# A recurrent-block kernel on eight cores: 96 columns of lead, narrower first chunks, fillers ahead of the input, and new instruction orders

## The chip, the cores and the metric

One Trainium2 chip, eight NeuronCores, one launch. Every core runs the same program on its own data; no core talks to another. The time is device microseconds of the slowest core. A batch row of 1024 tokens is shared by two cores: the even core takes the first part, the odd core the second.

## The reference, cut to what matters

```python
x = L0_attn_x                                   # (4, 1024, 128)
xn = layernorm(x)
s = attn(xn, Wqkv, Wout)                        # "block branch": 16 heads of 8, causal inside blocks of 32
g = silu(ffn(xn, wqkv, q_scale, ..., w2, b2))   # "main branch": two layers, below
return x + s * g

def layer(x, ...):                              # DEPTH = 2
    h = shift_token(x)                          # second half of the features from one token earlier
    q, k, v = split(h @ wqkv)                   # 8 heads of 64
    q, k = rotary_xpos(l2norm(q) * qs, l2norm(k) * ksc)
    o = local_attention(q, k, v)                # window 64: own window and the one before
    x = x + o @ wo
    h = layernorm(shift_token(x)) * lg + lb
    a, gate = split(h @ w1 + b1)                # 2 x 341
    return x + (a * gelu(gate)) @ w2 + b2
```

Each token depends on the 66 tokens ahead of it in each layer, so a core that starts in the middle of a row computes 132 tokens (HALO) whose results are not its own.

## The kernel before, in words

A core holds 640 tokens as columns (features on the 128 partitions), in five tiles of 128. Work that runs by column (layer norm, feed-forward, gate) goes by three chunks of 256, 256 and 128 columns, CHUNKS. Work of the local attention goes by tile; a number i from 0 to 9 is a tile of the first layer (0 to 4) or the second (5 to 9). The even core starts at token 0, the odd one at token 384.

Five engines run each its own list of steps, written out by hand: PE_STEPS, ACT_STEPS, DVE_STEPS, POOL_STEPS, and the DMA issues of the sync engine in code order. An engine takes its steps strictly in that order and waits at each for semaphores. `take(bank, ...)` makes TensorE wait until the readers of what a PSUM bank held before are done; the banks come from the tables B_*.

The steps that the text speaks of:

- start: `n_centre`, `n_square`, `n_variance`, `n_logarithm`, `n_inverse`, `n_scale` make the normalised input X of a chunk; `n_shift` shifts it into R; `input_high` and `input_low` split it for the three-pass projections (lsplit). `wqkv_high` and `wqkv_low` split the weights the same way. `warm` is a filler: a 128x128 product of a constant with itself whose result nobody reads.
- main branch: `q_project`, `k_project`, `v_project` (three products of 512 columns each); `q_sum`, `k_sum`, `q_multiply`, `k_multiply` on VectorE; `q_add`, `k_add`, `q_scale`, `k_scale` on GpSimd; `q_turn`, `k_turn` (transposes); `scores`, `maxima`, `subtract`, `p_turn`, `exps`, `values`, `normalise`, `o_turn`, `output`, `x_add`. Then by chunk the feed-forward: `f_centre`, `f_variance`, `f_scale`, six products in three `f_ups`, gelu in `f_gate`, `f_hidden`, three products in `f_down`, `f_add`. `f_bias` is 12 one-column products for each layer.
- block branch: `a_project` (four for a chunk), `a_multiply`, `a_rotate`, `a_expand`, `a_scores`, `a_maxima`, `a_subtract`, `a_turn`, `a_exps`, `a_values`, `a_spread`, `a_output`, `a_normalise`, `a_out_turn`, `a_out_project`, by tile.

An f32 product stands in the trace as two passes, an f32r or bf16 product and a transpose as one; counts such as x12 are passes.

## Time and profile before

| | us |
|---|---|
| median of 3 runs (range) | 154.06 (153.99 to 154.13) |
| the profiled execution | 154.22 |
| its span, core 5, the slowest | 152.4 |
| spans of the eight cores | 149.3 to 152.4 |

The span goes from the first to the last instruction of a core; the profiled execution's time is 1.82 us over it. The page gives busy times and, in 40 equal slices of the span, the clock that TensorE was granted (9 is full speed, 2.4 GHz; 5 is half, 1.2 GHz). The stages of the table by stretches are cut at four marks: the arrival of the input, the first projection, the fall of the clock, and `scores:0`, the first scores of the main branch.

### The profile page before, as it was taken

Reading aid. Unit: us, or ns where it says so; the run is one execution under the profiler, and the core shown is the slowest. Engines: PE = TensorE matmul, PEld = TensorE weight load, DVE = VectorE, ACT = ScalarE, POOL = GpSimd, SP = SyncE. Lnnn points to the kernel's source line nnn. Section 1 sums busy time; section 2 is a strip of 40 time slices with the busy share of each in tenths; the row PEclk is TensorE's granted clock in tenths of the full one; section 3 lists DMA queues with packets and bytes.
Section 4 is the critical chain, followed back from the end, with each engine's and each line's share of the span. In section 5 each row is a group of like instructions: output and inputs, shape, how many; then the busy total and the mean of one; then the engine's idle time right before and its main releaser. Section 6 shows DMA issues by size and latency. Waiting matters only on the chain.

```text
span 152.4 us, 4815 instructions; the slowest of 8 cores (149.3 to 152.4 us)
## 1 busy us (share of the span) xinstructions
PE 140.4 (92%) x1809; PEld 116.4 (76%) x1809; DVE 122.4 (80%) x256; ACT 92.8 (61%) x201; POOL 62.5 (41%) x67
## 2 busy tenths in 40 slices
PE   0799799989999999999999989999999999999980
PEld 0798578867888887877788876888988888887860
DVE  3238999988689899767999999999986797466684
ACT  3263868744589344685756855968636964437940
...
PEclk9999999955999999999999999999999999999997
...
DMA packets 5734, 8.74 MB, mean 57 GB/s; under 512 B 656, under 2 KB 2832, under 8 KB 5712
## 3 DMA queue, kind: packets, MB, share of 16 engines
...
HBM read 5.58 MB, written 0.33 MB: 39 GB/s over the span
## 4 chain that ended last, share of the span: by engine, by line
PE 71%; DVE 4%; issue 2%; ACT 1%; DVEq 0%
PE ps L443 54%; PE ps L452 17%; DVE lsplit L966 1%; DVE R L1067 1%; DVE smax L1010 0%; DVE ksin L1002 0%; DVE prob L1019 0%; DVE A_OUT L1081 0%; DVE kcos L1004 0%; ACT A_OUT L762 0%; DVE R L1041 0%; DVE x_in L1083 0%; ACT tanh L859 0%; DVE A_OUT L1076 0%; DVEq L331 0%
## 5 line engine op out<-in xcount | busy, mean ns | idle before, releaser
L443 PE MATMUL ps<-wqkv,lsplit 128*128 128x512 f32 x90 | 27.9, 441 | 0.7 <-DVE lsplit L971 0.5
L443 PEld LDWEIGHTS ps<-wqkv,lsplit 128*128 128x128 f32 x90 | 16.9, 203 | 5.1 <-issue 1.4
L1157 POOL TENSOR_TENSOR kr<-kcos,ksin 128x512 f32<-128x512 f32 x10 | 13.2, 1317 | 14.8 <-DVE kcos L1004 13.2
L1150 POOL TENSOR_TENSOR qr<-qr,rnorm 128x512 f32<-128x512 f32 x10 | 10.6, 1062 | 10.0 <-ACT rnorm L791 9.9
L443 PE MATMUL ps<-fx,w 128*128 128x256 f32 (+3 forms) x72 | 14.7, 350 | 0.0
L1010 DVE TENSOR_REDUCE smax<-ps 128x4 f32<-128x512 f32 x20 | 12.8, 683 | 2.3 <-PE ps L443 2.2
L822 ACT ACTIVATE pT<-ps 128x512 f32<-128x512 f32 x20 | 11.0, 600 | 5.5 <-PE ps L452 5.5
L1145 POOL TENSOR_TENSOR qr<-qcos,qsin 128x512 f32<-128x512 f32 x10 | 12.8, 1278 | 3.5 <-DVE qcos L983 2.9
L698 ACT ACT_TABLE_LOAD x10 | 12.8, 1283 | 0.9 <-PEq L1241 0.7
L1019 DVE TENSOR_TENSOR prob<-ps,smax 128x512 f32<-128x512 f32 x20 | 12.8, 680 | 0.0
L443 PEld LDWEIGHTS ps<-fx,w 128*128 128x128 f32 (+1 forms) x72 | 10.9, 178 | 2.3 <-issue 0.6
L1136 POOL TENSOR_TENSOR kexp<-kR,const 128x512 f32<-128x512 f32 x5 | 5.4, 1091 | 16.1 <-PE ps L443 16.1
L443 PEld LDWEIGHTS ps<-VB,pT 128*64 128x64 f32 x160 | 10.1, 137 | 2.4 <-issue 2.2
L443 PE MATMUL ps<-V,pT 128*64 128x65 f32 x160 | 11.5, 224 | 0.0
L443 PE MATMUL ps<-VB,pT 128*64 128x65 f32 x160 | 11.5, 224 | 0.0
L443 PE MATMUL ps<-oT,wo 128*128 128x128 f32 x80 | 11.2, 282 | 0.0
L827 ACT ACTIVATE oT<-ps 128x512 f32<-128x512 f32 x10 | 6.0, 597 | 8.4 <-PE ps L452 8.4
L1162 POOL TENSOR_TENSOR kr<-kr,rnorm 128x512 f32<-128x512 f32 x10 | 10.5, 1050 | 1.3 <-ACT rnorm L791 1.1
L452 PE MATMUL ps<-const,prob 128*128 128x128 f32 x80 | 10.9, 276 | 0.0
L443 PEld LDWEIGHTS ps<-oT,wo 128*128 128x128 f32 x80 | 9.8, 191 | 1.2 <-issue 0.7
L443 PE MATMUL ps<-kT,qT 64*64 64x128 f32 x320 | 10.5, 269 | 0.0
L443 PEld LDWEIGHTS ps<-V,pT 128*64 128x64 f32 x160 | 10.1, 137 | 0.0
...
## 6 DMA issues: line engine op xcount, KB each, us to landing
...
```

The source lines that it names most:

```text
L443: return nc.tensor.matmul(out_, l, r, start=start, stop=stop, skip_group_check=True)
L452: return nc.tensor.matmul(out_, in_, ident, is_transpose=True, start=True, stop=True, skip_group_check=True)
L698: act.add_instruction(mybir.InstLoadActFuncSet(name=nc.get_next_instruction_name(), engine=mybir.EngineType.Activation, act_func_set_id=wh ...
L822: nc.scalar.activation(pT[:, grp, :], ps[:, B_PT[n], :], ACT.Exp).then_inc(l_exp[grp], 1)
L827: nc.scalar.activation(oT[:], ps[:, B_OT[i], :], ACT.Copy).then_inc(l_oT, 1)
L1010: v.tensor_reduce(smax[:, i % 2, PAIRS * grp:PAIRS * (grp + 1)], ps[:, B_S[2 * i + grp], :].rearrange("p (s k) -> p s k", s=PAIRS), AX_X, ...
L1019: v.tensor_tensor(prob[:, i % 2, grp, :].rearrange("p (s k) -> p s k", s=PAIRS), ps[:, B_S[2 * i + grp], :].rearrange("p (s k) -> p s k", ...
L1136: g.tensor_tensor(kexp[:, t % 2, :].rearrange("p (b h k) -> p b h k", b=BLKS, h=INGRP), tile(kR, t).rearrange("p (b k) -> p b k", b=BLKS). ...
L1145: g.tensor_tensor(qr[:, i % 2, :], qcos[:], qsin[:], ALU.add).then_inc(l_qadd, 1)
L1150: g.tensor_tensor(hd(qr[:, i % 2, :]), hd(qr[:, i % 2, :]), rnorm[:, i % 2, 0:HEADS].unsqueeze(2).broadcast_to([P, HEADS, HD]), ALU.mult). ...
L1157: g.tensor_tensor(kr[:, i % 2, :], kcos[:], ksin[:], ALU.add).then_inc(l_kadd, 1)
L1162: g.tensor_tensor(hd(kr[:, i % 2, :]), hd(kr[:, i % 2, :]), rnorm[:, i % 2, HEADS:2 * HEADS].unsqueeze(2).broadcast_to([P, HEADS, HD]), AL ...
```

## The change

LEAD is 96. The even core now starts 96 tokens ahead of the row, on zeros, and its own results begin at column 96; the odd core starts at token 384 as before and owns columns from 132 on. So no core needs the first 96 columns of the block branch or of the second layer's feed-forward, nor the first 64 of the first layer's feed-forward, and the code leaves them out. Real masks for the columns ahead of the row, and one extra VectorE instruction in each layer (`keep_or_clear`), keep the even core's columns ahead of the row out of its own. The input's chunks are now 128, 256 and 256 columns. Eighteen fillers stand in the list where there were sixteen, four of them ahead of `n_centre:0`. All step lists and bank tables are new.

```diff
+LEAD = 96
-CHUNKS = [(t, min(CW, TOKENS - t)) for t in range(0, TOKENS, CW)]
+ICHUNKS = [(0, P), (P, CW), (P + CW, CW)]
+WHOLE = [(t, min(CW, TOKENS - t)) for t in range(0, TOKENS, CW)]
+ACHUNKS = [(LEAD, P - LEAD)] + ICHUNKS[1:]
+FCHUNKS = [[(max(t, first), t + w - max(t, first)) for t, w in WHOLE] for first in (WIN, LEAD)]
...
-B_APROJ = (0, 4, 7, 6, 1, 3, 7, 6, 2, 5, 3, 2)
+B_APROJ = (5, 6, 1, 4, 2, 0, 5, 1, 7, 4, 2, 7)
...
             def a_project(n):
                 c, j = n // 4, n % 4
-                w = CHUNKS[c][1]
+                w = ACHUNKS[c][1]
...
             def a_scores(t):
+                banks = [B_ASCORE[t] + g for g in range(GROUPS)] if t else [B_ASCORE[t]]
...
+                if t == 0:
+                    for g in range(GROUPS):
+                        last = mm(ps[32 * g:32 * g + 32, banks[0], 0:P], qA[32 * g:32 * g + 32, LEAD:P],
+                                  kexp[32 * g:32 * g + 32, par, 0:P], False, True)
...
             def a_values(t):
-                for b in range(BLKS):
+                for n, b in enumerate(a_blocks(t)):
...
             def project(i, part, bank, made):
-                pe.wait_ge(l_split, NCH * L + m // TPC + 1)
+                pe.wait_ge(l_split, NCH * L + (m // TPC if L else input_chunk(m)) + 1)
...
             def scores(i):
-                    kind = 1 if w else min(m, 1)
+                    kind = 0 if m == 0 else 1 if m == 1 and w == 0 else 2
...
             def f_centre(f):
-                start, w = CHUNKS[c]
+                start, w = FCHUNKS[L][c]
...
+            def keep_or_clear(last, r, count):
+                last.then_inc(lead_in, 1)
+                dve.wait_ge(lead_in, count)
+                return v.tensor_scalar(r[64:P, LEAD:LEAD + 1], r[64:P, LEAD:LEAD + 1], keep[64:P], None, ALU.mult)
...
-        start = (core % 2) * LATER
+        start = LATER if core % 2 else -LEAD
```

The same narrowing stands in `a_turn`, `a_output`, `a_out_turn`, `a_out_project`, `a_rotate`, `a_expand`, `a_maxima`, `a_subtract`, `a_spread`, `a_normalise` (one block of 32 columns for tile 0 where there were four) and in `f_variance`, `f_ups`, `f_down`, `f_square`, `f_logarithm`, `f_inverse`, `f_gate`, `f_scale`, `f_hidden`, `f_add` and the gate (192 columns for 256 in the first layer's first chunk, 160 for 256 in the second's).

How the lists move, at three places. The start of TensorE's list, before:

```order
L443 MATMUL ps<-x_in,centre_w 128x256
L443 MATMUL ps<-mean_w 128x128 x3
L443 MATMUL ps<-sq,mean_w 128x256
L443 MATMUL ps<-mean_w 128x128 x13
L443 MATMUL ps<-wqkv,lsplit 128x512 x3
L443 MATMUL ps<-x_in,centre_w 128x256
L443 MATMUL ps<-wqkv,lsplit 128x512 x3
L443 MATMUL ps<-x_in,centre_w 128x128
L443 MATMUL ps<-wqkv,lsplit 128x512 x6
L443 MATMUL ps<-X,awt 128x256
L443 MATMUL ps<-sq,mean_w 128x256
L443 MATMUL ps<-sq,mean_w 128x128
```

and now:

```order
L463 MATMUL ps<-mean_w 128x128 x4
L463 MATMUL ps<-x_in,centre_w 128x128
L463 MATMUL ps<-mean_w 128x128
L463 MATMUL ps<-sq,mean_w 128x128
L463 MATMUL ps<-mean_w 128x128 x12
L463 MATMUL ps<-wqkv,lsplit 128x512 x6
L463 MATMUL ps<-mean_w 128x128
L463 MATMUL ps<-x_in,centre_w 128x256 x2
L463 MATMUL ps<-sq,mean_w 128x256 x2
L463 MATMUL ps<-X,awt 128x32 x4
L463 MATMUL ps<-awt,X 32x128 x4
L463 MATMUL ps<-X,awt 128x256 x4
```

Four fillers have gone ahead of the first product with the input; of the twelve 512-wide products that stood here only the six of tile 0 are left, and those of tile 1 come behind all of these rows.

The start of VectorE's list, before (mean_w is what the fillers multiply, R, VB and kT are cleared, lsplit is the split input):

```order
L884 MEMSET mean_w 128x128
L887 TENSOR_TENSOR centre_w<-const,mean_w 128x128
L892 MEMSET R 64x1 x2
L893 MEMSET VB 64x8x64
L894 MEMSET kT 128x4x64
L913 TENSOR_TENSOR wqkv<-wqkv_in,wqkv 128x512
L899 TENSOR_TENSOR X<-sq,ps 128x256
L966 CAST lsplit<-R 128x256
L971 TENSOR_TENSOR lsplit<-R,lsplit 128x256
L913 TENSOR_TENSOR wqkv<-wqkv_in,wqkv 128x512
L988 TENSOR_REDUCE nt<-sq 128x8
```

and now:

```order
L924 MEMSET VB 64x8x64
L925 MEMSET kT 128x4x64
L912 MEMSET floor 128x1
L913 MEMSET floor 128x1
L914 MEMSET floor 128x1
L915 MEMSET mean_w 128x128
L918 TENSOR_TENSOR centre_w<-const,mean_w 128x128
L930 TENSOR_TENSOR X<-sq,ps 128x128
L1004 CAST lsplit<-R 128x128
L1009 TENSOR_TENSOR lsplit<-R,lsplit 128x128
L944 TENSOR_TENSOR wqkv<-wqkv_in,wqkv 128x512 x2
L1026 TENSOR_REDUCE nt<-sq 128x8
```

The clearing has gone ahead of mean_w, and the first third of the weights is split behind the split of the input.

TensorE around `scores:0` (the first lmask row; `vecs,w_in` is f_bias), before:

```order
L443 MATMUL ps<-vecs,w_in 128x1 x2
L443 MATMUL ps<-vecs,w_in 85x1
L443 MATMUL ps<-vecs,w_in 128x1 x2
L443 MATMUL ps<-vecs,w_in 85x1
L443 MATMUL ps<-wqkv,lsplit 128x512 x3
L452 MATMUL ps<-const,kr 128x128 x4
L443 MATMUL ps<-X,awt 128x128 x2
L443 MATMUL ps<-wqkv,lsplit 128x512 x9
L452 MATMUL ps<-const,kr 128x128 x4
L443 MATMUL ps<-lmask,ident_bf 64x512 x4
L443 MATMUL ps<-kT,qT 64x128 x16
```

and now:

```order
L463 MATMUL ps<-vecs,w_in 128x1 x2
L463 MATMUL ps<-vecs,w_in 85x1
L463 MATMUL ps<-X,awt 128x256
L472 MATMUL ps<-const,kr 128x128 x4
L463 MATMUL ps<-wqkv,lsplit 128x512 x3
L463 MATMUL ps<-X,awt 128x256
L463 MATMUL ps<-wqkv,lsplit 128x512 x3
L472 MATMUL ps<-const,kr 128x128 x4
L463 MATMUL ps<-wqkv,lsplit 128x512 x3
L472 MATMUL ps<-const,qr 128x128 x4
L463 MATMUL ps<-lmask,ident_bf 64x512 x4
L463 MATMUL ps<-kT,qT 64x128 x16
```

Of the nine 512-wide products before the scores, six (the v projections of tiles 2 and 3) now stand behind them. The last one-column products of the second f_bias are the first rows here in both; before, the first f_bias stood right ahead of it, and now five steps of other work lie between the two.

## Rows read from the trace of the kernel before

**Rows 1.** The page: busy time by engine, and the span in 40 slices.
```profile
PE 140.4 (92%) x1809; PEld 116.4 (76%) x1809; DVE 122.4 (80%) x256; ACT 92.8 (61%) x201; POOL 62.5 (41%) x67
...
PEclk9999999955999999999999999999999999999997
```

**Rows 2.** The slowest core: span, and mean granted TensorE clock.
```profile
core 5: 152.4 us, clock 0.971
```

**Rows 3.** Core 5 by stages: length, busy time by engine, granted clock, DMA.
```profile
4.68:12.12 7.44, 7.40 (x37) 6.88 (x37) 2.74 (x5) 3.26 (x7) 2.77 (x6) 1.00 0.98 278
12.12:30.82 18.70, 17.57 (x93) 13.94 (x93) 18.11 (x36) 13.63 (x35) 16.10 (x18) 1.00 0.64 193
30.82:37.64 6.82, 6.07 (x21) 5.09 (x21) 6.26 (x16) 3.01 (x8) 4.95 (x5) 0.50 0.00 1
...
37.94:148.03 110.09, 109.10 (x1660) 90.30 (x1659) 91.68 (x187) 70.82 (x148) 38.43 (x36) 1.00 0.09 22
148.03:152.40 4.37, 0.00 (x1) 0.00 (x0) 2.19 (x7) 0.82 (x4) 0.00 (x0) 0.76 0.14 45
```

**Rows 4.** Core 0, from its first score to its last product, same columns.
```profile
34.85:144.93 110.08, 109.09 (x1660) 90.31 (x1659) 92.98 (x190) 70.91 (x149) 39.55 (x38) 1.00 0.09 22
```

**Rows 5.** Timeline of core 5's TensorE ahead of scores:0 (start, length, passes).
```profile
23.18 3.04 PE L443 MATMUL ps<-wqkv,lsplit 128*128 128x512 f32 x12
...
28.72 1.33 PE L443 MATMUL ps<-vecs,w_in 128*128 128x1 f32 x12 [0.31 <-DVE rot L908]
...
33.20 4.19 PE L443 MATMUL ps<-wqkv,lsplit 128*128 128x512 f32 x9
```

**Rows 6.** The same timeline later: the down projections and tile 0's block branch.
```profile
85.19 1.46 PE L443 MATMUL ps<-hid,w 128*128 128x256 f32 x6
86.49 0.60 PE L452 MATMUL ps<-const,pA 128*128 128x128 f32 x4
...
146.68 0.91 PE L443 MATMUL ps<-hid,w 128*128 128x128 f32 x6
147.42 0.61 PE L443 MATMUL ps<-oAT,awt 128*128 128x128 f32 x4
...
76.11 1.95 PE L443 MATMUL ps<-awt,X 128*32 128x128 f32 x64
...
55.38 0.38 PE L443 MATMUL ps<-amask,ident_bf 128*128 128x128 bf16 x4
55.69 0.50 PE L443 MATMUL ps<-kexp,qA 32*32 32x128 f32 x32
56.12 1.09 PE L452 MATMUL ps<-const,prob 128*128 128x128 f32 x8
```

**Rows 7.** Timeline of all engines at the start of core 5.
```profile
0.93 0.17 DVE L884 MEMSET mean_w<- 128x128 f32 x1
...
4.68 1.19 PE L443 MATMUL ps<-x_in,centre_w 128*128 128x256 f32 x2 [4.68 <-DMA x_in<-in_xT]
...
6.84 0.69 DVE L913 TENSOR_TENSOR wqkv<-wqkv_in,wqkv 128x512 fp32r<-128x512 f32 x1 [2.92 <-ACT wqkv L747]
...
7.80 4.28 PE L443 MATMUL ps<-mean_w 128*128 128x128 f32 x26
...
11.90 1.23 DVE L913 TENSOR_TENSOR wqkv<-wqkv_in,wqkv 128x512 fp32r<-128x512 f32 x1
```

**Rows 8.** Timeline of core 5's VectorE (an idle time stands in brackets).
```profile
22.96 1.40 DVE L908 TENSOR_TENSOR rot<-ps,arot 128x256 f32<-128x256 f32 x4
24.29 0.68 DVE L1002 TENSOR_TENSOR ksin<-ps,lrot 128x512 f32<-128x512 f32 x1
24.89 0.68 DVE L1004 TENSOR_TENSOR kcos<-ps,lrot 128x512 f32<-128x512 f32 x1
...
27.47 0.90 DVE L966 CAST lsplit<-R 128x128 fp32r<-128x128 f32 x1
...
39.29 1.29 DVE L1010 TENSOR_REDUCE smax<-ps 128x4 f32<-128x512 f32 x2 [1.78 <-PE ps L443]
```

More of the change, by code:

```diff
@@ L150 @@
+    f_gate:12 f_gate:13 gate_tanh:0 f_gate:14 f_gate:15 f_gate:16 f_gate:17 a_kept:2 a_out_turned:3 a_out_turned:4
+    gate_tanh:1 a_kept:3 a_kept:4 gate_tanh:2
 """
 DVE_STEPS = """
-    constants:0 zeros:0 wqkv_low:0 n_scale:0 input_high:0 input_low:0 wqkv_low:1 q_sum:0 q_multiply:0 q_sum:1
-    k_sum:0 k_multiply:0 wqkv_low:2 a_multiply:0 n_scale:1 n_scale:2 a_multiply:1 a_multiply:2 a_multiply:3
-    k_sum:1 input_high:1 q_multiply:1 input_low:1 a_multiply:4 a_multiply:5 a_multiply:6 a_multiply:7 k_multiply:1
@@ L170 @@
-    f_scale:4 f_scale:5 gate_product:0 a_normalise:3 a_normalise:4 f_hidden:12 f_hidden:13 f_hidden:14 f_hidden:15
-    gate:0 f_hidden:16 f_hidden:17 f_add:4 f_add:5 gate_product:1 gate_product:2 gate:1 gate:2
+    zeros:0 constants:0 n_scale:0 input_high:0 input_low:0 wqkv_low:0 wqkv_low:1 q_sum:0 k_sum:0 q_multiply:0
+    k_multiply:0 n_scale:1 wqkv_low:2 a_multiply:0 a_multiply:1 a_multiply:2 n_scale:2 input_high:1 a_multiply:3
+    input_low:1 a_multiply:4 a_multiply:5 a_multiply:6 a_multiply:7 input_high:2 a_spread:0 q_multiply:1 q_sum:1
@@ new lines @@
+    input_low:2 k_sum:1 k_multiply:1 f_bias_add:0 q_sum:2 a_multiply:8 a_multiply:9 q_multiply:2 q_sum:3 k_sum:2
+    k_multiply:2 a_multiply:10 a_multiply:11 f_bias_add:1 k_sum:3 q_multiply:3 k_multiply:3 maxima:0 k_sum:4
+    maxima:1 subtract:0 subtract:1 q_multiply:4 maxima:2 maxima:3 subtract:2 subtract:3 a_spread:1 q_sum:4
+    normalise:0 maxima:4 maxima:5 k_multiply:4 maxima:6 maxima:7 subtract:4 subtract:5 normalise:1 subtract:6
+    subtract:7 a_maxima:0 a_subtract:0 x_add:0 wqkv_low:3 wqkv_low:4 x_add:1 normalise:2 normalise:3 f_scale:0
@@ new lines @@
+    maxima:8 maxima:9 subtract:8 subtract:9 f_hidden:0 f_hidden:1 f_hidden:2 a_maxima:1 x_add:2 x_add:3
+    a_subtract:1 f_add:0 input_high:3 input_low:3 a_normalise:0 a_maxima:2 wqkv_low:5 f_scale:1 a_subtract:2
+    k_sum:5 q_sum:5 k_multiply:5 q_multiply:5 normalise:4 k_sum:6 q_sum:6 f_hidden:3 q_multiply:6 f_hidden:4
+    f_hidden:5 k_multiply:6 x_add:4 maxima:10 maxima:11 subtract:10 f_add:1 input_high:4 input_low:4 subtract:11
+    a_normalise:1 f_scale:2 a_spread:2 a_spread:3 k_multiply:7 q_multiply:7 k_sum:7 f_hidden:6 f_hidden:7
@@ L210, in build @@
         const = sb("const", [P, CONST_W])
-        ident, hmask, pmask = (const[:, a0:b0] for a0, b0 in CONST.values())
+        ident, hmask, pmask, keep = (const[:, a0:b0] for a0, b0 in CONST.values())
         ident_bf = sb("ident_bf", [P, P], BF16)
@@ L1175, in shape_constants @@
     c = {}
-    i = np.arange(P) % WIN
-    k = np.arange(2 * WIN)
-    ok = np.where(k[None] < WIN, k[None] >= i[:, None], k[None] - WIN <= i[:, None])
-    first = ok & (k[None] >= WIN)
-    local = [np.where(m, 0, NEG) for m in (first, ok)]
+    first = max(-start, 0)
+    i, k = np.arange(P)[:, None] % WIN, np.arange(2 * WIN)[None]
+    band = np.where(k < WIN, k >= i, k - WIN <= i)
+    real = band & ((k >= first) == (WIN + i >= first))
+    after = band & (WIN + k >= first)
+    local = [np.where(m, 0, NEG) for m in (real, after, band)]
     i, k = np.arange(P) % ABLK, np.arange(ABLK)
@@ L1185, in shape_constants @@
     pmask = p[:, None] // ABLK == np.arange(INGRP)[None]
-    c["const"] = np.concatenate([np.eye(P), hmask, pmask], 1).astype(f)
+    c["const"] = np.concatenate([np.eye(P), hmask, pmask, np.full((P, 1), start >= 0)], 1).astype(f)
     c["masks"] = np.concatenate([*local, block_mask], 1).astype(f)
```

355 lines of the change are left out of this document (184 added, 171 removed).

## The prediction

> **What bounds the kernel now.** I read the page first: TensorE is busy for 140.4 of 152.4 us, 92%, and its granted clock is 9 in every slice but two, at about 30 to 38 us, where it is 5 [rows 1]. Then the cores: core 5 is the slowest, at a mean clock of 0.971 [rows 2]. Then the slowest core by stages [rows 3]. From the input's arrival at 4.68 us to the first projection at 12.12 us TensorE runs fillers, since the input goes through ten dependent steps. From there to 30.82 us VectorE is busy for 18.11 of 18.70 us, TensorE for 17.57: both are full, and VectorE leads. Then 6.82 us at the half clock, 1.2 GHz. From the first scores (`scores:0`, 37.94 us) to the last product (148.03 us) TensorE is busy for 109.10 of 110.09 us, while VectorE has a sixth of the time free. Core 0 reaches its first scores 3.1 us sooner and needs 110.08 us from there [rows 4]: this stretch, the body, is as long on a core that is early as on one that is late, so it is bounded by TensorE's own products. The tail is 4.37 us. So the time is four numbers: start of `scores:0`, body, tail, and what lies around the span: 37.94 + 110.09 + 4.37 + 1.82 = 154.22, the profiled execution, which is 0.16 over the median of 154.06.
>
> **The body: less work.** A down projection of 256 columns takes three products from 85.19 to 86.49, 0.433 us each; one of 128 columns takes 0.247 [rows 6]. By proportion a column costs 1.69 ns, by the difference of the two 1.45. A chunk of the feed-forward has 11 products (one for the mean, one for the variance, six up, three down). The first layer loses 64 columns, the second 96: 160 x 11 x 1.69 ns = 2.98 us, at least 2.55; I take 2.8. In the block branch's tile 0, `a_values` takes 0.95 us now (64 passes for two tiles in 1.95) and keeps 4 of 16 products, which stand ahead of `scores:0`: all 0.95 leaves the body. `a_scores:0` takes 0.74 us (55.38 to 56.12); a quarter would be 0.19, but the four that stay hide less behind each other, so I take 0.45 off (0.3 to 0.55). `a_turn:0` loses three of four transposes of 0.11 (0.60 us less an overlap of 0.16, for four): 0.33. `a_output:0` has 32 passes like `a_scores`, 0.43; three quarters are 0.3. The last transpose and product of tile 0 shrink to a quarter, about 0.2 [rows 6]. Together 5.0 us (4.5 to 5.4).
>
> Two things are added. The v projections of tiles 2 and 3 come behind `scores:0`: four projections take 3.04 us at the full clock [rows 5], so two take 1.52. And small tile-shaped groups now stand alone between full-width products, some three more changes of shape. At such a change the next group begins 0.07 us before the last one ends (55.69 + 0.50, then 56.12), without one 0.16 (85.19 + 1.46, then 86.49) [rows 6], so a change costs 0.09 and the three 0.3 us. The Trainium skill, "TensorEngine Tiling (Array Packing)", Key Properties, states that changing the tiling mode drains TensorE; it speaks against cutting small groups loose, and the rows agree that it costs something. If a drain cost as much as one whole small group, 0.38 us for the masks at 55.38 [rows 6], the three would take back 1.1 us and the body would be 107.7.
>
> The two extra instructions of `keep_or_clear` and their waits stand on VectorE, in the chain from the first layer's feed-forward to the second layer's input. No row shows one on 64x1; the nearest, the write of mean_w, takes 0.17 us [rows 7]. I take 0.3 us for both, hidden behind the transposes and block-branch products that TensorE has there; without that cover it is 0.3 on the path. The body becomes 110.09 - 5.0 + 1.52 + 0.3 = 106.9 us.
>
> **The head: up to `scores:0`.** The input chain is 7.44 us long on 256 columns [rows 3] and now runs on 128. Halved products keep 0.247 / 0.433 = 57% of their time [rows 6]; at that share the chain takes 4.3 us (bounds: 3.7 if all is by width, 5.5 if the waits between the steps don't shrink). `wqkv_low:0`, done at 7.5 us before, now stands behind the split: 0.69 more, or 1.23 as beside GpSimd's tables at 11.90 [rows 7]. First projection: 4.68 + 4.3 + 0.7 = 9.7 us, 2.4 us sooner. The arrival at 4.68 I leave as it is: the first chunk is half as large, but const and the weights around it are not.
>
> That gain is partly returned. The first chunk holds tile 0 alone, so tile 1's projections must wait for the second chunk. VectorE decides when. A 512-wide instruction takes a place of 0.60 us in its stream, a 256-wide one 0.33 (four in 1.33) [rows 8]. From the first `q_sum`, which I put 1.6 us behind the first projection (the projection's 0.76, then the square), at 11.3: six 512-wide ones and about 1 us of waiting for the k projection of the same tile, which waits for its own third of the weights: 15.9. Then `n_scale`, the last third of the weights, narrow `a_multiply`, the split of chunk 1 and `a_multiply:4`, on whose bank `q_project:1` waits: 18.7. In the list up to `k_multiply:3` I count 25 places of 0.60 (15.0), ten of 0.33 (3.3), four halves of splits at 0.40 to 0.90 (2.0), small ones (0.9): 21.2, with the wait 22.2, so VectorE is ready for its first maximum at 33.5. Before, that came at 39.29, with one more pair of 0.60 done [rows 8], 1.35 us behind the start of `scores:0`. By VectorE `scores:0` thus starts at 33.5 - 1.35 = 32.2.
>
> TensorE from 18.7: nine projections at 0.76 (6.84), four `a_project` at 0.43 (1.73), two `f_bias` at 1.25 (the one at 28.72 takes 1.33 less overlap), four groups of transposes at 0.44 (1.76): 12.8, and 0.6 for a bank that `a_spread:0` must free: 32.1. The two agree; I take 32.0. In this sum no stretch runs at the half clock. Before, three projections at 33.20 took 4.19 us, 1.40 each for 0.76 [rows 5].
>
> **The fillers** ahead of the input cost nothing: TensorE waits for the input there and nobody waits for TensorE; I give them no gain either. Thirteen fillers from 7.80 us on take 4.28 us [rows 7], 0.33 each, where a 128-column product later takes 0.247: the first of them run at the half clock. If the clock is up at 9.7 us on each core, the first two projections take 0.76 each, and if it isn't 1.40, 1.3 us more for both, of which VectorE sees about half. The Trainium skill, "TensorE: Matmul & The Clock Gate", What's actually happening, states that the throttled clock is the default state and that activity releases it. By that rule earlier fillers are worth at most that half.
>
> **Sum.** 32.0 + 106.9 + 4.37 + 1.82 = 145.1 us for an execution like the profiled one, 144.9 as a median.
>
> **The rivals.**
> 1. *The clock falls again in the head.* Before, it fell on the core shown after two neighbouring `f_bias` (one-column products) and two waits of TensorE; the two are now apart. But between the first projections and `a_project:4` TensorE now has little: `n_variance:2` waits in bank 0 for `q_multiply:0`, `a_project:2` in bank 1 for `k_multiply:0`, at 15.9. About 2.5 us of idle time lies there. If the clock falls on one core, the 6.82 us of [rows 3] at half cost 3.4 us of work at most and a shorter fall half of that. With VectorE hiding part, 1.5 to 3 us: 146.5 to 148. For it: the list's gap. Against: 1.1 us of idle time between 12.12 and 30.82 us [rows 3] did not do it before the end of that stage.
> 2. *Supply holds the head back.* The splits take their long time (0.90 for 128 columns at 27.47 [rows 8]), and GpSimd, whose tables, additions and scalings queue behind VectorE, frees `q_turn:2` late. Each is some 0.5 us; together `scores:0` effectively at 34 to 35: 147 to 148.
> 3. *The head goes better*: the chain at its 3.7, an early clock, waits that overlap: 30.0 at `scores:0`, and 5.4 off the body: 142.5.
> 4. *Slower.* With TensorE's work trimmed, VectorE or GpSimd becomes the bound in the second layer: from `k_project:5` to `k_turn:5` two sums, four 512-wide multiplications, two additions and two scalings stand in a chain that other products must cover. If each of the second layer's five tiles made TensorE wait 1.9 us, the 9.3 us gained would be gone: over 154.4. VectorE's 90.30 of 110.09 us [rows 3] (and some 89 of 107) speaks against it.
> 5. *It doesn't do what it says*: the narrow products cost as much as the wide. 0.247 against 0.433 excludes it.
>
> **How the numbers follow.** Forecast (143.4 to 146.4) 0.58; rivals 1 and 2 (146.4 to 149.5) 0.24; rival 3 (below 143.4) 0.14; rival 4 or anything past 149.5 0.04, half of it slower than before. The predicted time is 144.9; the range 142 to 149 leaves out about 0.1. Changes within 0.2% (0.3 us) could not be told from none. Faster 0.97, same 0.01, slower 0.02.
>
> **What would show it.** The first projection near 9.7 and tile 1's near 18.7 us; `scores:0` near 32 on the slowest core; from there to the last product 106 to 108 us; a tail of 4.4; the half clock absent after the first 11 us. The prediction fails if the body is not shorter by 3 us or more (then products don't bound it), or if `scores:0` comes after 35 us, by a wait on VectorE or by the clock.

## The result

| | before | after |
|---|---|---|
| time, median (lowest to highest) | 154.03 us (153.56 to 154.13) | 148.88 us (148.25 to 149.24) |
| ratio to before, 95% interval | 1 | 0.9667 (0.9629 to 0.9705) |
| slowest core of the profiled run: span + around it | 152.4 + 1.8 | 147.1 + 1.8 = 148.94 us |
| start of `scores:0` | 37.94 | 35.49 |
| body | 110.09 | 107.59 |
| tail | 4.37 | 4.03 |

The change makes the kernel 3.3% faster, 5.15 us; 9.1 us were forecast (144.9 us), with a range of 142 to 149. Executions in which cores of a die run at a lower clock throughout (0.82 to 0.96) are left out of every ratio and count here, though not of the medians.

The page of after, the lines that answer to [rows 1]:
```profile
PE 137.2 (93%) x1735; PEld 114.7 (78%) x1735; DVE 118.6 (81%) x258; ACT 92.5 (63%) x202; POOL 61.7 (42%) x67
...
PEclk9999959999999999999999999999999999999999
```
TensorE has 3.2 us less to do, and one slice of 40 still shows the half clock, at about 18 to 21 us, earlier than before.

Span and mean granted clock of the cores, as [rows 2]:
```profile
core 1: 146.9 us, clock 0.988
...
core 4: 144.2 us, clock 1.000
core 5: 147.1 us, clock 0.988
```
The two slowest cores are those with the lowest clock. Core 4, on which the clock doesn't fall, is 2.9 us faster than core 5. The mean clock tells of a fall: of all the cores profiled here, those on which the clock fell before the last product show 0.989 or less, the others 0.991 or more. By that mark it fell on 2, 8, 5 and 4 cores in the four executions of after, 19 of 32, and on 300 of 344 in those of before. So the profiled execution has the fewest falls of the four, and none of the four is without.

Core 5 by stages, as [rows 3] (length, busy time of TensorE, its weight loads, VectorE, ScalarE, GpSimd, granted clock, DMA share, GB/s), and under it core 4:
```profile
4.70:11.29 6.59, 6.59 (x31) 6.36 (x31) 2.99 (x5) 2.72 (x7) 2.32 (x3) 1.00 0.95 286
11.29:18.00 6.71, 5.64 (x36) 4.18 (x35) 5.24 (x9) 5.05 (x13) 3.92 (x5) 1.00 0.98 305
18.00:21.41 3.41, 3.41 (x9) 2.70 (x8) 2.55 (x12) 1.15 (x4) 3.34 (x6) 0.50 1.00 324
21.41:35.49 14.08, 13.43 (x78) 10.66 (x76) 13.22 (x28) 9.76 (x23) 11.73 (x12) 1.00 0.23 62
35.49:143.08 107.59, 106.01 (x1580) 88.95 (x1579) 91.38 (x194) 72.06 (x154) 39.45 (x37) 1.00 0.10 22
143.08:147.11 4.03, 0.00 (x0) 0.00 (x0) 1.87 (x6) 0.47 (x2) 0.00 (x0) 1.00 0.15 49
```
```profile
4.32:9.70 5.38, 5.38 (x31) 5.15 (x31) 1.78 (x5) 2.72 (x7) 0.71 (x1) 1.00 0.91 250
9.70:18.00 8.30, 7.19 (x42) 5.24 (x41) 7.28 (x17) 5.71 (x15) 6.60 (x9) 1.00 0.97 297
18.00:32.68 14.68, 13.88 (x81) 11.05 (x80) 13.84 (x32) 10.24 (x25) 13.84 (x15) 1.00 0.47 138
32.68:140.24 107.56, 105.97 (x1580) 88.94 (x1579) 91.34 (x194) 71.99 (x154) 39.42 (x37) 1.00 0.10 22
```
Read the two against each other. The bodies are equal, 107.59 and 107.56 us, as they were before [rows 3, 4]. All of the difference lies ahead of `scores:0`: 35.49 against 32.68 us. Core 5 gets its input 0.38 us later; it then needs 6.59 us to the first projection where core 4 needs 5.38; and from there to `scores:0` 24.20 us (11.29 to 35.49) where core 4 needs 22.98. In that last stretch core 5 runs 3.41 us at 0.50, 1.2 GHz, just after 6.71 us in which TensorE was busy for 5.64. On core 4 the clock stays.

TensorE's timeline on core 5 there, as [rows 5] (start, length, passes; idle time before it in brackets):
```profile
6.42 5.12 PE L463 MATMUL ps<-mean_w 128*128 128x128 f32 x24
11.29 1.64 PE L463 MATMUL ps<-wqkv,lsplit 128*128 128x512 f32 x6
...
15.62 0.67 PE L463 MATMUL ps<-sq,mean_w 128*128 128x256 f32 x2 [0.87 <-DVE qcos L1021]
...
16.82 0.60 PE L463 MATMUL ps<-X,awt 128*128 128x32 f32 x4 [0.16 <-DVE kcos L1042]
...
17.70 3.53 PE L463 MATMUL ps<-X,awt 128*128 128x256 f32 x8
```
Twelve fillers take 5.12 us, and `q_project:0` starts right behind the last of them. The granted clock reads 1.00 there only because the trace's record of it begins with the rise, at 11.17 us on this core; that the fillers ran at the half clock is told by their length, 0.43 us each. On core 4, where the record begins at 8.25 us, the same twelve take 3.90. Then TensorE waits 0.87 us for `q_multiply:0` and 0.16 for `k_multiply:0`, the two places that rival 1 named. All eight cores have these two waits (0.85 to 0.87 and 0.16 us), so the waits alone don't decide where the clock falls. Here it fell on the two cores on which it had risen last, at 10.8 and 11.2 us, against 8.2 to 9.9 on the other six; that the late rise is the reason is not shown, and in experiment 2 a core with its rise at 11.4 us kept the clock. Behind them `a_project:4` to `7` take 3.53 us, 0.88 each; by [rows 6] a product of 256 columns takes 0.43 at the full clock.

VectorE and GpSimd on core 5, in answer to [rows 7, 8]: `wqkv_low:0`, and the tables beside it.
```profile
9.11 1.17 DVE L944 TENSOR_TENSOR wqkv<-wqkv_in,wqkv 128x512 fp32r<-128x512 f32 x1
```
```profile
8.97 0.75 POOL L1167 TENSOR_TENSOR lrot<-ltab,vecs 128x320 f32<-128x320 f32 x1 [5.73 <-DMA ltab<-in_ltab]
9.69 1.20 POOL L1170 TENSOR_TENSOR lrot<-ltab,vecs 128x320 f32<-128x320 f32 x1
10.85 1.20 POOL L1167 TENSOR_TENSOR lrot<-ltab,vecs 128x320 f32<-128x320 f32 x1
```
`wqkv_low:0` is done at 10.28 us, a microsecond before `q_project:0` begins. It took 1.17 us; [rows 7] have 0.69 and 1.23 for it.

The trimmed products, as [rows 6]: the feed-forward's up products by width (after ×count: busy time in us, mean ns of one pass; a product has two), and tile 0's block branch.
```profile
L463 PE MATMUL ps<-fx,w 128*128 128x256 f32 x16 | 3.9, 384 | 0.2 <-DVE R L1113 0.2
...
L463 PE MATMUL ps<-fx,w 128*128 128x128 f32 x16 | 2.4, 284 | 0.0
```
```profile
51.74 0.23 PE L463 MATMUL ps<-amask,ident_bf 128*128 128x128 bf16 x1
51.90 0.42 PE L463 MATMUL ps<-kexp,qA 32*32 32x128 f32 x8
...
57.18 0.27 PE L472 MATMUL ps<-const,pA 128*128 128x128 f32 x1
```
A pass takes 384 ns at 256 columns and 284 at 128, so a column of a product costs 2 x 100 / 128 = 1.56 ns, between the prediction's 1.45 and 1.69. `a_scores:0`, masks and scores, now holds TensorE from 51.74 to the next group at 52.25 us, and `a_turn:0` is one pass.

### The profile page after: what moved, and what is told of

Read it like the earlier page. It is cut to its first block, busy times and chain, and to the rows that moved or that the text cites. A ratio compares the mean times of both kernels' runs of the same rounds, so it can differ in the third digit from the quotient of the medians.

```text
span 147.1 us, 4668 instructions; the slowest of 8 cores (144.1 to 147.1 us)
## 1 busy us (share of the span) xinstructions
PE 137.2 (93%) x1735; PEld 114.7 (78%) x1735; DVE 118.6 (81%) x258; ACT 92.5 (63%) x202; POOL 61.7 (42%) x67
## 3 DMA queue, kind: packets, MB, share of 16 engines
HBM read 5.64 MB, written 0.28 MB: 40 GB/s over the span
## 4 chain that ended last, share of the span: by engine, by line
PE 62%; DVE 19%; issue 9%; ACT 5%; DMA 2%; DVEq 1%; SPq 0%; ACTq 0%
PE ps L463 48%; PE ps L472 14%; DMA x_in<-in_xT 2%; DVE R L1113 2%; DVE nt L1026 2%; DVE qsin L1019 2%; ACT L726 2%; DVE ksin L1040 2%; DVE prob L1057 1%; DVE qcos L1021 1%; DVE kcos L1042 1%; DVE hid L1104 1%; ACT gel L884 1%; ACT sq L799 1%; DVE vexp L981 1%
## 5 line engine op out<-in xcount | busy, mean ns | idle before, releaser
L463 PE MATMUL ps<-wqkv,lsplit 128*128 128x512 f32 x90 | 26.5, 421 | 0.8 <-DVE lsplit L1009 0.5
L1206 POOL TENSOR_TENSOR kr<-kcos,ksin 128x512 f32<-128x512 f32 x10 | 12.8, 1282 | 31.3 <-DVE kcos L1042 31.3
L463 PEld LDWEIGHTS ps<-wqkv,lsplit 128*128 128x128 f32 x90 | 15.8, 192 | 4.9 <-issue 1.6
L1194 POOL TENSOR_TENSOR qr<-qcos,qsin 128x512 f32<-128x512 f32 x10 | 12.8, 1278 | 7.0 <-DVE qcos L1021 7.0
L726 ACT ACT_TABLE_LOAD x10 | 12.8, 1283 | 0.9 <-PEq L1291 0.7
L463 PE MATMUL ps<-fx,w 128*128 128x256 f32 (+7 forms) x72 | 13.0, 327 | 0.2 <-DVE R L1113 0.2
L463 PEld LDWEIGHTS ps<-fx,w 128*128 128x128 f32 (+1 forms) x72 | 10.6, 178 | 1.7 <-issue 0.5
L463 PE MATMUL ps<-VB,pT 128*64 128x65 f32 x160 | 11.4, 224 | 0.2 <-DVE pA L971 0.2
L463 PE MATMUL ps<-oT,wo 128*128 128x128 f32 x80 | 11.1, 282 | 0.2 <-ACT oT L858 0.2
L463 PE MATMUL ps<-mean_w 128*128 128x128 f32 x36 | 8.2, 410 | 2.0 <-DVE mean_w L915 2.0
L463 PEld LDWEIGHTS ps<-kT,qT 64*64 64x64 f32 x320 | 9.4, 133 | 0.7
## 6 DMA issues: line engine op xcount, KB each, us to landing
w_in<-in_w SPq DMA_DIRECT2D x1, 682.0 KB, 10.8
```

Of the source, the lines that this page charges most:

```text
L463: return nc.tensor.matmul(out_, l, r, start=start, stop=stop, skip_group_check=True)
L726: act.add_instruction(mybir.InstLoadActFuncSet(name=nc.get_next_instruction_name(), engine=mybir.EngineType.Activation, act_func_set_id=wh ...
L1194: g.tensor_tensor(qr[:, i % 2, :], qcos[:], qsin[:], ALU.add).then_inc(l_qadd, 1)
L1206: g.tensor_tensor(kr[:, i % 2, :], kcos[:], ksin[:], ALU.add).then_inc(l_kadd, 1)
```

## The experiments

Two theories. **A:** the head's missing 3.5 us on the slowest core are losses of three kinds (the clock falls again in the gap between the first projections and `a_project:4`; cold fillers hold `q_project:0`; GpSimd's tables slow `wqkv_low`), and since the slowest of eight cores sets the time, each must go on all cores. **B:** the head is held by VectorE's list whatever the clock does, and what is missing was never there to be had. For the body: the terms of the prediction's sum against the waits that take their place. Runs of one group shared the runs of the kernel before (groups: 1 to 4, 5 to 8, 9 to 11, 12); across groups the ratio to before is compared. The last column counts the cores with a mean clock of 0.989 or less, those on which the clock fell before the tail, out of all cores of all executions.

| experiment | median us | ratio (95%) | cores with a fall |
|---|---|---|---|
| after | 148.88 | 0.9667 (0.9629 to 0.9705) | 19 of 32 |
| 1 gap filled | 147.94 | 0.9611 (0.9573 to 0.9650) | 2 of 48 |
| 2 five fillers fewer | 148.46 | 0.9643 (0.9608 to 0.9677) | 14 of 48 |
| 3 no fillers ahead of `n_variance:0` | 149.23 | 0.9689 (0.9652 to 0.9726) | 29 of 48 |
| 4 feed-forward untrimmed | 151.66 | 0.9835 (0.9796 to 0.9874) | 26 of 48 |
| 5 = 1 + 2 | 147.89 | 0.9644 (0.9592 to 0.9697) | 6 of 48 |
| 6 = 5 + tables later | 146.47 | 0.9539 (0.9494 to 0.9584) | 0 of 40 |
| 7 before, with fillers | 153.33 | 0.9973 (0.9935 to 1.001) | 16 of 80 |
| 8 `v_project:2,3` ahead | 151.33 | 0.9849 (0.9799 to 0.9898) | 25 of 48 |
| 9 `v_project:2` ahead | 149.50 | 0.9713 (0.9689 to 0.9738) | 14 of 32 |
| 10 tables later alone | 148.61 | 0.9661 (0.9636 to 0.9685) | 17 of 40 |
| 11 = 6 + norm of chunk 1 sooner | 146.46 | 0.9523 (0.9499 to 0.9546) | 0 of 40 |
| 12 = 1 + tables later | 147.00 | 0.9535 (0.9497 to 0.9572) | 0 of 40 |

**1. The gap filled.**
```diff
-B_WARM = (0, 0, 0, 0, 1, 2, ..., 2)
+B_WARM = (0, 0, 0, 0, 1, 2, ..., 2, 7, 7, 7, 7, 7)
-    n_variance:2 a_project:0 a_project:1 a_project:2
+    warm:18 warm:19 warm:20 warm:21 n_variance:2 a_project:0 a_project:1 warm:22 a_project:2
```


> Five fillers more (128-column products of mean_w, into bank 7, which is free there): four ahead of n_variance:2, where TensorE of the changed kernel idles 0.87 us, and one ahead of a_project:2, where it idles 0.16. Theory (the clock fell in the head on the slowest cores, since TensorE had little to do between the first projections and a_project:4): the granted clock stays at 2.4 GHz on every core from its first rise to the end, q_project:1 follows q_project:0 by some 9.2 us on every core (10.6 on cores 1 and 5 of the changed kernel), the body stays at 107.6, and the slowest core's span falls by about 1.4 us: 147.3 us by the median where the changed kernel has 148.9. Rival (the head is held by its supply, the half clock only fills waits): q_project:1 comes when q_multiply:0 and k_multiply:0 have freed the banks; the same time, 148.6 to 149.2. Second rival (fillers are never free): each takes 0.22 us at the full clock, 0.2 to 1.1 us slower.

No core's clock falls in the head of the profiled run. On the slowest, core 6 (145.9 us), from `q_project:0` on:
```profile
11.13:20.53 9.40, 9.12 (x53) 7.26 (x54) 8.39 (x19) 6.21 (x16) 6.29 (x8) 1.00 0.97 290
```
From `q_project:0` to `q_project:1` it takes 9.40 us (10.6 on core 5 of after, 9.4 on its core 0, which had no fall), and the body is 107.59 again. The time falls by 0.9 us where 1.5 was expected: what is left stands ahead of `q_project:0`, which comes at up to 11.31 us. The intervals of the two overlap (0.9629 to 0.9650), so the time alone doesn't decide; the clock does: it falls on 2 cores of 48, where it fell on 19 of 32. Those two, in two executions, are the slowest of theirs, with the two longest times (148.34 and 148.35 us). A's first part is borne out, and B as put in the expectation falls.

**2. Five fillers fewer.**
```diff
-    warm:12 warm:13 warm:14 warm:15 warm:16 q_project:0 k_project:0 warm:17 n_centre:1
+    q_project:0 k_project:0 warm:17 n_centre:1
```


> The last five fillers ahead of the first projection (warm:12 to warm:16) are left out. Theory (on the cores whose clock rises late, the fillers at the half clock, 0.43 us each, stand in TensorE's queue ahead of q_project:0 after its weights are there: on core 5 of the changed kernel wqkv_low:0 was done at 10.28 us and q_project:0 came at 11.29, right behind warm:16): q_project:0 comes at 9.7 to 10.4 us on every core, scores:0 of the slowest cores up to 0.9 us sooner, 148.0 to 148.6 us. Rival (the fillers pay for themselves through the clock): with five fewer, the clock rises later or falls more often, the first projections run at 1.2 GHz, and the time is 149.5 to 151. Second rival (nothing waits for TensorE there): no difference, 148.9.

`q_project:0` comes at 8.75 to 10.88 us (9.70 to 11.29 in after), but the clock falls on three cores, as here on the slowest, core 2:
```profile
10.23:17.26 7.03, 5.83 (x33) 4.06 (x34) 6.01 (x9) 4.92 (x13) 5.40 (x7) 1.00 0.99 310
17.26:20.67 3.41, 3.41 (x9) 2.69 (x10) 2.69 (x11) 1.28 (x4) 3.34 (x5) 0.50 0.93 275
```
0.4 us sooner in the median; the intervals overlap, so by time alone nothing is settled.

**3. Late fillers.**
```diff
-    warm:0 warm:1 warm:2 warm:3 n_centre:0 warm:4 n_variance:0 warm:5
+    n_centre:0 n_variance:0 warm:5
```


> The five fillers ahead of the first n_variance (warm:0 to warm:4) are left out, so that TensorE's first product is n_centre:0 at about 4.5 us instead of a filler at 2.02. Theory, as in the prediction (fillers from the first microsecond on cost nothing and bring nothing): the clock rises between 7.6 and 11.2 us as in both kernels, scores:0 and the time stay, 148.4 to 149.4. Rival (the early fillers bring the clock up): the first rise comes about 2.5 us later on most cores, the fillers ahead of q_project:0 then run at 0.43 us each on every core, the first projection comes at 11 us and later, and the time is 150 to 151.5.

The clock rises at 8.5 to 10.2 us, no later than in after (8.2 to 11.2), and the time is not told from after's. Starting in the first microseconds buys nothing that can be measured. Six of eight cores lost the clock again in this profiled run, as core 3 below, and two in that of after; over all executions it is 29 of 48 and 19 of 32, the same share.
```profile
17.06:20.48 3.42, 3.42 (x16) 2.49 (x16) 2.94 (x10) 1.92 (x6) 3.35 (x5) 0.50 0.96 283
```

**4. The feed-forward untrimmed.**
```diff
-... for first in (WIN, LEAD)]
+... for first in (0, 0)]
+GCHUNKS = [(max(t, LEAD), t + w - max(t, LEAD)) for t, w in WHOLE]
```
(gate, tanh and the store use GCHUNKS.)


> The feed-forward's trim alone is undone: both layers compute all 256 columns of their first chunk, as before, while gate and output keep the trimmed columns; everything else is the changed kernel. Theory (the body is bounded by TensorE's products, and 160 columns x 11 products at 1.45 to 1.69 ns are 2.55 to 2.98 us of the difference, 2.8 in the sum): the body is 110.2 to 110.7 us instead of 107.6 on every core, the head the same, and the time 151.4 to 152.0. Rival (the trimmed products only left waits behind them, the body has 1.6 us of waits where the kernel before had 1.0): 1.5 us or less comes back, under 150.4.

On core 0, from `scores:0` to the last product:
```profile
33.25:143.14 109.89, 108.58 (x1580) 90.06 (x1579) 92.44 (x194) 72.86 (x154) 39.41 (x37) 1.00 0.10 21
```
Core 0 of after has 107.60 us there, busy 105.99. The trim removes 2.59 us of products and 2.29 us of time; 0.3 is left behind as waits. The rest of the 2.8 us in the time is no matter of the trim: on the slowest core here, core 1, `scores:0` comes at 35.91 us, 0.42 later than on core 5 of after, as its input came 0.42 later (5.12 against 4.70).

**5. Both filler changes**, 1 and 2 together.


> The first two experiments together: five fillers in the gaps ahead of n_variance:2 and a_project:2, and none of warm:12 to warm:16 ahead of the first projection. Theory (two separate losses on the slowest cores, the clock that falls in the gap and cold fillers ahead of q_project:0): both gains stay, q_project:0 at 10.9 us or sooner on every core, no fall of the clock before the end, scores:0 of the slowest core at 33.5 to 34.0, 147.2 to 147.6 us. Rival (the clock stayed up in the gap only because of the fillers ahead of the first projection as well): it falls again on some core, 148.0 to 148.6.

No gain over 1. Seven cores keep the clock; on core 7 TensorE now waits 1.35 us ahead of `q_project:0`, whose weights come late beside the tables, and the clock falls there:
```profile
10.40 0.94 PE L463 MATMUL ps<-wqkv,lsplit 128*128 128x512 f32 x3 [1.35 <-DVE wqkv L944]
```
```profile
8.28:11.69 3.41, 1.83 (x11) 1.22 (x10) 2.85 (x4) 1.63 (x4) 2.69 (x3) 1.00 1.00 303
11.69:15.10 3.41, 3.41 (x10) 2.61 (x11) 2.05 (x4) 1.46 (x4) 1.10 (x2) 0.50 0.98 302
```
The fall that the rival warned of came, but on this core at the first projection and not in the gap, and 147.89 lies between the two forecasts. That the five fillers would have kept the clock there is likely, not shown: with them it fell on 2 cores of 48 (experiment 1), without them on 6.

**6. Tables later.**
```diff
 def tables(n):
     pool.wait_ge(vecs_in, 16)
+    if n == 0:
+        pool.wait_ge(wqkv_made, 2)
-    ... q_add:0 tables:2 a_rotate:0 ... a_rotate:3 tables:3 k_add:1 ... q_scale:4 k_add:5
+    ... q_add:0 a_rotate:0 ... a_rotate:3 k_add:1 ... q_scale:4 tables:2 tables:3 k_add:5
```


> As the run before, and GpSimd's tables:0 and tables:1 wait until wqkv_low:1 is done, while tables:2 and tables:3, which the second layer alone reads, move behind q_scale:4. Theory (supply is the third loss: wqkv_low:0 to 2 take 1.17 to 1.24 us on VectorE beside the tables and 0.69 without them, and they stand in the chain to the first projection and to a_project:4): wqkv_low:0, 1 and 2 take 0.6 to 0.7 us each, q_project:0 comes some 0.5 us sooner and scores:0 0.5 to 1.2 us sooner than in the run before, 146.2 to 147.0 us. Rival (tables:0 and 1, started later, become the wait of q_multiply:0): q_multiply:0 comes at 14.3 us or later, and nothing is gained, 147.2 to 147.8.

VectorE's first two `wqkv_low` and `q_multiply:0`, then two stages, `q_project:0` to `q_project:1` and the body, both on core 5, and the spans of the fastest and one of the two slowest cores:
```profile
9.42 1.29 DVE L944 TENSOR_TENSOR wqkv<-wqkv_in,wqkv 128x512 fp32r<-128x512 f32 x2
...
13.12 0.68 DVE L1019 TENSOR_TENSOR qsin<-ps,lrot 128x512 f32<-128x512 f32 x1
```
```profile
10.21:19.16 8.95, 8.90 (x53) 7.34 (x54) 7.83 (x21) 6.20 (x16) 5.99 (x8) 1.00 0.98 300
...
32.76:140.34 107.58, 105.99 (x1580) 88.94 (x1579) 91.93 (x194) 72.04 (x154) 43.16 (x41) 1.00 0.10 22
```
```profile
core 4: 143.1 us, clock 0.997
...
core 7: 144.4 us, clock 0.998
```
The two `wqkv_low` take 1.29 us together, `q_multiply:0` comes at 13.12 (the rival wanted 14.3), and all eight cores lie between 143.1 and 144.4 us, `scores:0` at 31.49 to 32.76. This is the head that the prediction had written down, on all cores of all executions without a fall, and 1.4 us below experiment 5 in the same group.

**7. The kernel before, with its clock held.**
```diff
-    f_bias:0 f_bias:1 q_project:4 k_turn:0
+    f_bias:0 warm:16 ... warm:19 f_bias:1 q_project:4 warm:20 ... warm:23 k_turn:0
```


> The kernel before with eight fillers more, four between f_bias:0 and f_bias:1 and four ahead of k_turn:0, where its TensorE idles 0.31 and 0.75 us; nothing else of the change. Theory (the kernel before paid for its half clock on the slowest core, 6.8 us at 1.2 GHz, and that part of the gain is the clock's alone): the clock does not fall there, scores:0 comes at 34.9 to 36.0 us on every core instead of up to 37.9, the body stays at 110.1, and the time falls by 1.5 to 2.5 us, 151.7 to 152.7. Rival (the half clock was hidden behind VectorE, which was full there): 153.5 to 154.5.

On six cores the clock stays, `scores:0` comes at 34.8 to 35.8 us and the spans are 149.0 to 150.2; on cores 3 and 5 it falls all the same. Core 0, from the first projection to `scores:0`, then the fall on core 3:
```profile
12.38:35.82 23.44, 22.61 (x131) 18.67 (x132) 22.84 (x48) 16.22 (x42) 19.34 (x21) 1.00 0.51 155
```
```profile
30.26:33.68 3.42, 3.42 (x15) 3.13 (x16) 2.67 (x9) 1.09 (x4) 1.00 (x2) 0.50 0.01 2
```
From the first projection to `scores:0` core 0 takes 23.44 us and core 3 25.04 (12.10 to 37.14), so the fall costs 1.6 us, and the time, set by such a core, hardly moves. It shows the price for one core; the price for the kernel stays unclear, as the interval includes no change. The fillers did work, with falls on 16 cores of 80 where the kernel before has 300 of 344, but nine of ten executions still had at least one core with a fall, and the one without is the fastest (152.26 us).

**8. Both v projections ahead.**
```diff
-    q_turn:1 scores:0 v_project:2 v_project:3 q_turn:2
+    q_turn:1 v_project:2 v_project:3 scores:0 q_turn:2
```


> The changed kernel with v_project:2 and v_project:3 ahead of scores:0 again, and nothing else. Theory (TensorE is full on both sides of scores:0, so moving 1.52 us of projections across it moves the border and not the end): scores:0 1.5 us later on every core, the body 106.0 to 106.2 instead of 107.6, and the same time, 148.5 to 149.3. Rival (TensorE waits ahead of scores:0 for its supply, so they are hidden there): scores:0 less than 1 us later and the time 0.5 us or more shorter, under 148.4.

Both expectations fall: it is slower than after, by the ratios 0.9849 and 0.9667, some 2.8 us. What TensorE waits for on core 0 from 31 to 44 us, and its body:
```profile
PE ps L463 <- ACT qT L835: 0.9, 1, 0.9
PE ps L472 <- DVE prob L1057: 0.9, 1, 0.9
```
```profile
35.58:143.00 107.42, 104.78 (x1574) 87.87 (x1573) 89.88 (x191) 69.89 (x148) 37.27 (x35) 1.00 0.10 22
```
The first wait is that of `v_project:2` for bank 5, which `q_copy:1` still reads: it comes with this edit's choice of bank. The second stands behind `scores:0`, where TensorE of after has none (core 0, 30 to 41 us). The body has six passes fewer, 1.52 us of products by [rows 5], and 1.21 us less busy time of TensorE, and is 0.18 us shorter (107.60 on core 0 of after).

**9. One of them ahead**, with `q_turn:1` in bank 1.
```diff
-B_QT = (5, 5, ...
+B_QT = (5, 1, ...
-    k_project:4 q_turn:1 scores:0 v_project:2 v_project:3 q_turn:2
+    k_project:4 v_project:2 q_turn:1 scores:0 v_project:3 q_turn:2
```


> The changed kernel with v_project:2 alone ahead of scores:0, and q_turn:1 moved to bank 1, so that v_project:2 doesn't wait in bank 5 for q_copy:1, as it did for 0.93 us when both projections were moved. Theory (behind scores:0 the projections cover VectorE's maxima:0 to subtract:1, on which q_turn:3 waits in bank 2; with both moved it waited 0.89 us there): no wait ahead of scores:0, scores:0 0.7 to 0.8 us later, but the body falls by 0.4 us or less, since q_turn:3 now waits 0.3 to 0.5 us; 149.1 to 149.8 us. Rival (only the bank made the earlier run slow, and the move itself is neutral): scores:0 0.76 us later, the body 0.76 us shorter, 148.5 to 149.2 us.

```profile
PE ps L472 <- POOL qr L1199: 0.4, 1, 0.4
```
```profile
29.96:32.33 2.37, 2.37 (x16) 1.90 (x16) 2.37 (x7) 1.65 (x4) 1.69 (x2) 1.00 0.00 0
32.33:139.73 107.40, 105.44 (x1577) 88.37 (x1576) 90.75 (x193) 71.55 (x152) 39.39 (x36) 1.00 0.10 22
```
From `k_turn:1` to `scores:0` 2.37 us instead of 1.67, the body 107.40 instead of 107.60. The wait is there, with the expected size, but elsewhere: `q_turn:2` for GpSimd's `q_scale:2`, not `q_turn:3` for VectorE. The theory is borne out in its sum: the projections behind `scores:0` cover the engines that feed what follows.

**10. Tables later alone.** 

> The changed kernel with GpSimd's tables alone moved (0 and 1 behind wqkv_low:1, 2 and 3 behind q_scale:4), and no other filler or gap changed. Theory (three separate losses): wqkv_low:0 to 2 at 0.7 us each, but q_project:0 still right behind warm:16 on cores whose clock rises late, and the clock still falls on some; 0.7 to 1.4 us under the changed kernel, 147.5 to 148.2. Rival (the tables only moved a wait to TensorE's fillers and to the gap, and the earlier run won by the three together): 148.4 to 149.2.

The two `wqkv_low` take 1.29 us together, but on core 0 `q_project:0` stands behind fillers until 10.62 although `wqkv_low:0` was done at 9.84, and the clock falls on three cores:
```profile
9.15 1.29 DVE L944 TENSOR_TENSOR wqkv<-wqkv_in,wqkv 128x512 fp32r<-128x512 f32 x2
```
```profile
8.16 2.70 PE L463 MATMUL ps<-mean_w 128*128 128x128 f32 x16
10.62 1.64 PE L463 MATMUL ps<-wqkv,lsplit 128*128 128x512 f32 x6
```
```profile
16.55:19.96 3.41, 3.41 (x16) 2.52 (x16) 2.59 (x10) 1.92 (x6) 1.86 (x3) 0.50 0.97 283
```
Its ratio is after's. The rival is right: one loss removed on its own shows nearly nothing, as another one sets the slowest core.

**11. The second chunk's norm sooner**, on top of 6.
```diff
-    n_square:2 wqkv_high:2 n_logarithm:1 n_inverse:1 n_logarithm:2
+    n_square:2 n_logarithm:1 n_inverse:1 wqkv_high:2 n_logarithm:2
-    q_multiply:0 k_multiply:0 n_scale:1 wqkv_low:2
+    q_multiply:0 n_scale:1 k_multiply:0 wqkv_low:2
-    a_project:3 a_values:0 a_project:4 ... a_project:7 v_project:0 q_project:1
+    a_project:3 a_project:4 ... a_project:7 v_project:0 a_values:0 q_project:1
```
(with a_project:2 in bank 7 and a_values:0 in bank 3)


> The fastest version so far (146.47 us: gap filled, five fillers fewer, tables later), with the second chunk's norm moved forward: n_logarithm:1 and n_inverse:1 ahead of wqkv_high:2 on ScalarE, n_scale:1 ahead of k_multiply:0 on VectorE, a_project:2 in bank 7 instead of waiting in bank 1 for k_multiply:0, and a_values:0 behind v_project:0 in bank 3. Theory (a_project:4 waits for n_shift:1, which waits for n_scale:1 behind k_multiply:0): a_project:4 comes 0.6 to 1.0 us sooner, q_project:1 0.3 to 0.9 and scores:0 about 0.3 to 0.5 us sooner, 145.9 to 146.3 us. Rival (q_project:1 waits for a_multiply:4 by bank 2, and VectorE is full up to there): q_project:1 and the time stay, 146.3 to 146.7, or the longer idle stretch lets the clock fall on some core, 147 and more.

`a_project:4` comes at 14.82 to 16.09 us on the eight cores (15.36 to 16.63 in 6), `q_project:1` as late as in 6, at 18.05 to 19.29 (17.89 to 19.16). Between the two VectorE is busy throughout, and so is TensorE, as here on core 3:
```profile
16.09:19.29 3.20, 3.20 (x22) 2.06 (x21) 3.20 (x13) 2.23 (x7) 1.58 (x3) 1.00 0.99 291
```
The rival's outcome came, but not by the wait that it named. `q_project:1` does not wait for `a_multiply:4` in bank 2: on core 3 that ends at 18.58 us, 0.7 ahead of `q_project:1`, and by as much on every core. TensorE has its own list to do, with `a_values:0` now in this stretch (0.36 us). With the clock and the supply in order both engines are full here; that VectorE alone holds the head, as B says, is not shown.

**12. The five fillers back, with the gap filled and the tables later.** 

> The run with the gap filled, five fillers fewer and the tables later (146.47 us), with those five fillers (warm:12 to warm:16) back ahead of the first projection; nothing else. Theory (cold fillers hold q_project:0: with the tables moved, its weights are there at 9.8 to 10.1 us even on the latest core, and seventeen fillers end later than that wherever the clock rises after some 9 us): q_project:0 at 10.6 to 11.3 us on the late cores instead of 10.2 at most, and 0.4 to 0.9 us more, 146.9 to 147.4. Rival (the fillers cost nothing, as the prediction had it, and the whole gain is the gap's and the tables'): 146.3 to 146.7.

On core 7 `wqkv_low:0` ends at 10.03 us (9.33 + 0.69), the fillers a microsecond later:
```profile
9.33 0.69 DVE L944 TENSOR_TENSOR wqkv<-wqkv_in,wqkv 128x512 fp32r<-128x512 f32 x1
```
```profile
7.71 3.58 PE L463 MATMUL ps<-mean_w 128*128 128x128 f32 x19
11.04 1.63 PE L463 MATMUL ps<-wqkv,lsplit 128*128 128x512 f32 x6
```
`q_project:0` comes at up to 11.04 us (10.21 in 6), and the median is 0.5 us higher, as the theory wants; the ratio, against that group's own runs of before, is the same as that of 6. The trace shows the fillers' hold on late cores, the time doesn't establish its price.

The fastest versions are 6 and 11, 4.6 and 4.8% under the kernel before, and 1.3% and more under the changed one.

## Why the prediction was right and where it was wrong

By its own four numbers the profiled run is 148.94 = 145.1 + 3.49 (`scores:0`) + 0.69 (body) - 0.34 (tail). What was forecast as likeliest, 143.4 to 146.4, did not come about; rival 1, with a part of rival 2, did. Both of the signs that the prediction had set for its failing came: `scores:0` after 35 us by the clock, on cores 1 and 5, and a body that is shorter by less than 3 us (2.50). What it would have concluded from the second, that products don't bound the body, does not follow: TensorE is busy for 106.01 of 107.59 us.

The 3.49 us are 1.59 by a late first projection (11.29 for 9.7), 1.22 by the fall of the clock (24.20 us from there to `scores:0` on core 5, 22.98 on core 4), and 0.68 that core 4 needs as well, over the 22.3 of the sum.

*The step that failed* is "In this sum no stretch runs at the half clock". Rival 1 named the place and the two waits and priced them at 146.5 to 148 us; with rival 2's part it became 148.9. Its idle time was 1.07 us where it took 2.5, and the fall cost 1.2 us where it took 1.5 to 3. It was weighed too low, since 1.1 us of waits between 12.12 and 30.82 us had not let the clock fall before [rows 3]. In after it fell behind 1.07 us of waits between 11.29 and 18.00. For a program whose slowest core sets the time, the question is not whether a core keeps its clock but whether all eight do; in experiment 1 46 cores of 48 did, and the time is 0.6% less.

*The first projection* was put at 9.7 us: it came at 9.70 to 9.87 on cores 2, 3, 4 and 7, at 10.15 to 11.06 on cores 0, 1 and 6, and at 11.29 on core 5. The chain was well put, 4.3 us for 4.41 (4.70 to 9.11 on core 5). The sum lacked two things. `wqkv_low` was counted with 0.7, and 1.23 named beside the tables; it was beside them and took 1.17. And "The fillers ahead of the input cost nothing", as nobody waits for TensorE there, is the second step that failed, on late cores: the fillers stand ahead of `q_project:0` in TensorE's list, and on core 5 twelve of them at 0.43 us end a microsecond after the weights are there (experiment 12 shows the same on core 7). What that microsecond is worth in the time, experiments 2 and 12 don't establish. The Trainium skill, "TensorE: Matmul & The Clock Gate", What's actually happening, states that the throttled clock is the default and activity releases it. The traces agree, but the first fillers didn't advance the release (experiment 3).

*From tile 1's projections to `scores:0`* the sum was good: 12.8 + 0.6 us by TensorE, and 13.75 measured on core 4 (18.93 to 32.68). Part of that is luck: the 0.6 was meant for a bank that `a_spread:0` frees, and TensorE doesn't wait for that; it waits 0.6 us for the split of the input (`lsplit`) and 0.2 for `f_bias_add`. The lists' agreement at 32.0 us is met by experiment 6, 31.5 to 32.8.

*The body* was to shrink by 5.0 us of trim less 1.52 for the v projections and 0.3 for changes of shape, 3.2; it shrank by 2.50. TensorE's busy time fell by 3.09 us (109.10 to 106.01), close to the sum; what the sum had put at nothing are new waits in the body, and they rose from 0.99 to 1.58 us. By terms, each taken out of the changed kernel alone: the feed-forward gave 2.3 for 2.8 (experiment 4). The v projections cost some 0.2 for 1.52 (experiments 8 and 9), since TensorE would otherwise wait there. If the parts add up, all that is neither comes to some 0.4 where 1.9 was summed (2.2 less 0.3): the trim in the block branch and the new order brought less than their products' time. `a_turn:0` fell to one pass, as forecast, but `a_scores:0` holds TensorE for 0.51 us where 0.29 was forecast, so its nine passes do not shrink by their number. The block branch's trim was not undone by itself, so its share stays open. Errors of opposite sign left the body off by 0.7 only.

The 107.7 us that the prediction gave for a body in which each of three more changes of shape costs a whole small group agrees with 107.59 by accident. Counted on core 5, TensorE changes its tile shape (128, 64 or 32 rows and columns) 58 times in the body before and 59 times after, and at a change the next product begins 0.07 us ahead of the last one's end, by the median, in both; so there is one change more, not three, and at the prediction's 0.09 it costs 0.1 us.

*The tail* was left at 4.4 and fell to 4.03; VectorE has 1.87 us to do there, before 2.19 [rows 3].

Rivals 3, 4 and 5 did not occur: VectorE is busy for 91.38 of 107.59 us in the body, far from rival 4's point, and narrow products are cheaper by 1.56 ns a column.
